# A message layer of a graph network: products of the edge attributes with 256 columns in place of 128, and other PSUM banks for the sums

### Which function is being tuned?

```python
src, dst = edge_index[0], edge_index[1]
m_in = concatenate([h_node[src], h_node[dst], h_edge], axis=-1)     # 53125 x 384
m = silu(m_in @ msg_W1 + msg_b1) @ msg_W2 + msg_b2
agg = segment_sum(m, dst, num_segments=3125)
h_new = silu(concatenate([h_node, agg]) @ upd_W1 + upd_b1) @ upd_W2 + upd_b2
x = layernorm(h_node + h_new)
```

### Which lines change?

The f32 product of each chunk takes 256 columns of the weights, from `msg_e` on (the second 128 are `msg_2`, which lies behind it), and writes 256 columns of a bank; only the first 128 are read. A group so fills two banks in place of one. The sums of ranges, which had the other two, go in this layer to one bank for the sums (the same for every group) and two for the turned sums, and the matmuls of the sums wait for one copy more.

```diff
-        def window_ps(slot):
-            return banks[:, 2 * slot + 1, 0:2 * WIN]
+        def window_ps(slot, halves=2):
+            return banks[:, 2 * slot + 1, 0:2 * WIN] if halves == 2 else psum[:, 5 + slot, 0:WIN]
+
+        def sums_ps(slot, halves):
+            return acc_ps[:, slot if halves == 2 else 0, :]
...
         def pe_window(pe, T, g, j, halves):
             pe.wait_ge(S["oh"], T["oh"] + g + 1)
-            pe.wait_ge(S["win_out"], T["win_out"] + g)
+            pe.wait_ge(S["win_out"], T["win_out"] + g + 2 - halves)
             for c in range(GC):
                 at = (c % 2) * WIN
-                mm = pe.matmul(acc_ps[at:at + WIN, j % 2, 0:halves * D], oh_ring[:, j % OH_SLOTS, c, :],
+                mm = pe.matmul(sums_ps(j % 2, halves)[at:at + WIN, 0:halves * D], oh_ring[:, j % OH_SLOTS, c, :],
                                m_ring[j][:, c, 0:halves * D], start=(c < 2), stop=(c >= 2))
...
+            at_e = WEIGHTS["msg_e"][0]
+            msg_e_wide = w_all[:, at_e:at_e + 2 * D]
...
                 for c in range(GC):
-                    part, edges = banks[:, 2 * (j % 2), c * D:(c + 1) * D], slice(c * D, (c + 1) * D)
-                    pe.matmul(part, e_ring[:, j % E_SLOTS, edges], W("msg_e"), start=True, stop=False)
-                    pe.matmul(part, ohT_ring[:, j % 2, edges], tabd_parts[:, j % 2, 0, :], start=False, stop=False)
+                    at, edges = (c % 2) * 2 * D, slice(c * D, (c + 1) * D)
+                    bank = banks[:, 2 * (j % 2) + c // 2, :]
+                    part = bank[:, at:at + D]
+                    pe.matmul(bank[:, at:at + 2 * D], e_ring[:, j % E_SLOTS, edges], msg_e_wide, start=True, stop=False,
+                              skip_group_check=True)
+                    pe.matmul(part, ohT_ring[:, j % 2, edges], tabd_parts[:, j % 2, 0, :], start=False, stop=False,
+                              skip_group_check=True)
                     mm = pe.matmul(part, ohT_ring[UPPER, j % 2, edges], tabd_parts[UPPER, j % 2, 1, :],
-                                   start=False, stop=True)
+                                   start=False, stop=True, skip_group_check=True)
...
-                dve.tensor_tensor(a, a, banks[:, 2 * (j % 2), :].rearrange("p (c f) -> p c f", f=D),
+                dve.tensor_tensor(a, a, banks[:, 2 * (j % 2):2 * (j % 2) + 2, :].rearrange(
+                    "p b (q f) -> p (b q) f", f=2 * D)[:, :, 0:D],
                                   ALU.add).then_inc(S["pre"], 1)
```

### What does the profiler show before the change?

How to read it: one execution, slowest core, us unless ns; L and a number is a source line. 1 busy time by engine, 2 the same in 40 slices (tenths; PEclk the granted TensorE clock), 3 DMA queues, 4 the chain that set the end, 5 groups by cost and what they waited for, 6 DMA issues and landing times.

```text
span 4885.9 us, 57201 instructions
## 1 busy us (share of the span) xinstructions
PE 2848.9 (58%) x12423; PEld 1720.4 (35%) x12423; DVE 2122.7 (43%) x2953; ACT 1580.8 (32%) x3319; POOL 2137.1 (44%) x2027
## 2 busy tenths in 40 slices
PE   4567947767778433443587433335874433358687
PEld 1123424444444222322354322223543222235343
DVE  8877732332332533333474333335733333357401
ACT  6776022222222222222363222223632222236310
POOL 1005624445441255455464555554645555546100
PEclk8568965555555666777798676667986777779898
DMA  1002024333331355565485565554855655548400
GB/s 54 0 0 85 1 82 121 108 101 103 106 109 37 99 179 185 186 195 193 132 272 167 191 200 186 187 194 138 270 160 186 203 189 181 191 137 270 150 1 14
DMA packets 271497, 679.43 MB, mean 139 GB/s; under 512 B 48481, under 2 KB 81174, under 8 KB 270006
## 3 DMA queue, kind: packets, MB, share of 16 engines
q1 hardware_dynamic: 155574, 332.76, 21.4%
q0 software_dynamic: 73216, 190.95, 13.9%
q10 hardware_dynamic: 42624, 154.70, 8.4%
HBM read 502.27 MB, written 175.94 MB: 139 GB/s over the span
## 4 chain that ended last, share of the span: by engine, by line
PE 32%; another core or an unknown queue 26%; issue 18%; DVE 15%; DVEq 4%; ACT 4%; ACTq 1%; DMA 0%; SPq 0%; POOL 0%; POOLq 0%
PE psum L608 8%; PE psum L741 6%; PE psum L454 6%; DVE acc L1182 4%; PE psum L702 3%; PE psum L496 3%; PE psum L468 3%; DVEq L881 1%; DVE tN L1234 1%; PE psum L704 1%; DVE acc L894 1%; DVEq L398 1%; PE psum L546 1%; DVE tN L1190 1%
## 5 line engine op out<-in xcount | busy, mean ns | idle before, releaser
L741 PE MATMUL psum<-w_all,region 128*128 128x256 f32 x2496 | 844.2, 502 | 1301.8 <-ACT region L1433 757.5
L741 PEld LDWEIGHTS psum<-w_all,region 128*128 128x128 f32 x2496 | 608.7, 254 | 1537.2 <-issue 950.1
L378 POOL DMA_INDIRECT region<-tab,idx_ring x624 | 590.6, 947 | 765.2 <-issue 731.9
L378 POOL DMA_INDIRECT tN<-tab,idx_ring x624 | 590.5, 946 | 392.5 <-ACT idx_ring L373 204.2
L1190 DVE TENSOR_TENSOR region<-region,psum 128x1024 f32<-128x1024 f32 x156 | 190.2, 1220 | 886.2 <-remote 638.6
L1600 POOL TENSOR_TENSOR region<-node_no,dst_rel 128x256 f32<-128x256 f32 x312 | 384.8, 1234 | 322.9 <-ACT region L1477 241.0
L1447 ACT ACTIVATE psum<-region 128x1024 f32<-128x1024 f32 x156 | 160.2, 1027 | 840.4 <-DVE acc L1182 428.4
L1190 DVE TENSOR_TENSOR tN<-tN,psum 128x1024 f32<-128x1024 f32 x156 | 190.2, 1219 | 497.1 <-remote 351.5
L1182 DVE TENSOR_TENSOR acc<-acc,psum 128x1024 f32<-128x1024 f32 x312 | 379.5, 1216 | 51.9 <-issue 27.2
L702 PE MATMUL psum<-w_all,region 128*128 128x128 f32 x832 | 327.8, 494 | 106.2 <-ACT region L1388 62.3
L378 POOL DMA_INDIRECT region<-tabs,idx_ring x208 | 202.1, 972 | 325.2 <-issue 325.2
(11 more groups left out here) (253 smaller groups left out, 4128.0 us busy)
## 6 DMA issues: line engine op xcount, KB each, us to landing
region<-e_t SPq DMA_DIRECT2D x416, 256.0 KB
pre_dram<-region ACTq DMA_DIRECT2D x144, 512.0 KB
pre_dram<-tN ACTq DMA_DIRECT2D x144, 512.0 KB
region<-pre_dram SPq DMA_DIRECT2D x144, 512.0 KB, 4.5
tN<-pre_dram SPq DMA_DIRECT2D x144, 512.0 KB, 4.5
tA<-dst_row SPq DMA_DIRECT2D x78, 256.0 KB
adj_kept<-region SPq DMA_DIRECT2D x5, 2000.0 KB, 15.1
region<-adj_kept SPq DMA_DIRECT2D x5, 2000.0 KB, 17.0
```

The lines of the kernel that those rows point to most:

```text
L378: pool.indirect_dma_start(m_ring[j][:, c, at:at + width], None, table[:, :], bass.IndirectOffsetOnAxis(ap=idx_at(j, k)[:, c:c + 1], axis=0 ...
L741: mm = pe.matmul(banks[:, 2 * (j % 2) + c // 2, (c % 2) * 256:(c % 2) * 256 + 256], e_ring[:, j % E_SLOTS, c * D:(c + 1) * D], W(f"ee{l}") ...
```

### How fast was the old version?

| what | value |
|---|---|
| time before, median of 3 | 4872.59 us (4864.95 to 4885.92) |
| profiled execution, its own time | 4887.2 us |
| span of its profile | 4885.9 us |
| mean granted TensorE clock, whole span | 0.725 |
| busy share PE / DVE / ACT / POOL | 58% / 43% / 32% / 44% |
| products of the attributes, L702, first and last start | 687.6 and 1539.1 us |
| in 1200 to 1300 us: PE / DVE / ACT / POOL busy | 73.33 / 30.87 / 25.49 / 48.45 us |
| in 1200 to 1300 us: granted clock, DMA share | 0.50, 0.38 |

### Faster or slower?

Slower: a run takes 1.3% more time than it did.

The changed kernel takes 4932.88 us (median of 9 runs, 4910.53 to 4941.46), the kernel before 4863.62 us (10 runs). The ratio is 1.0131 with a 95% interval of 1.011 to 1.0153. The text goes by the ratio, 64 us slower; the two medians lie 69 us apart.

A forecast was written before the change was run, and what follows sets the result against it. Outside gather stalls, about half the edge loop's time, TensorE was taken to set the pace. Each of 26 half trips loses 1 us and wins 3 to 4, about 2.3 net, 60 us in all: 4812 us, range 4735 to 4965.

The forecast's parts named there:

- TensorE sets the pace only outside the stalls: Message layer's edge loop: TensorE's group sets the pace outside the gather stalls, in about half of the time.
- The extra columns cost 1.8 us a group at the low clock, 7.5 us in all: Edge loop at clock 0.50: four times 128 more columns add about 1.8 us to a group's 5.67, giving 7.5 us.
- The clock rises in most bursts of work: Edge loop: the denser stream lifts TensorE's clock in most bursts; it falls back in stalls, as in later layers.
- Where it rises, the groups before the next stall win 3 to 4 us: Edge loop, each of 26 half trips of 33 us: groups before the next stall are quicker, 3 to 4 us won.
- The first product after a stall loses 1 us: Edge loop, each half trip: the first product after a stall is still slow, 1 us lost.
- At the full clock a group takes 3.7 us: Edge loop at full clock: the old 5.67 us falls to 2.8, the extra to 0.9, together 3.7 us a group.
- The single bank and the later wait cost nothing: Scatter's wait for the previous copy of the sums: it ends while the next products still run, so nothing is counted.
- The strongest way to the other side: Edge loop's clock stays 0.50: 187 us lost if all exposed, about 90 outside stalls only; about 4960 us; slower 0.35.

### Why was the prediction wrong?

The main cause of the measured outcome: in the message loop the granted clock stays at 0.50 in nearly all places, so the 512 unread columns of a group of edges cost 1.70 us of TensorE (7.37 us a group in place of 5.67), and mainly one group in four is waited for. GpSimd gathers the rows of four groups (a half trip) in one burst, and the group that is waited for is the last one before a burst. While a burst runs, VectorE and ScalarE stand in a stall, TensorE pauses too, and its longer work is hidden there: between 1238 and 1251.2 us in the kernel after VectorE was busy for 0.00 us, ScalarE for 0.00 us and TensorE for 10.73 of 13.2 us. The bursts are 2.16 us farther apart, 34.81 in place of 32.65 us, which makes 50 us over the loop, and the groups behind the last burst add 10. The loop grew by 61 us, the kernel by 64 (ratio 1.0131). With 256 columns in that one group of four alone, the kernel was 46 us above the one that had the new banks and 128 columns throughout, of 65 us for the whole change.

**TensorE sets the pace only outside the stalls.** Right, and more sharply than it was put. In a half trip mainly one group waits for TensorE in a way that lasts. With 256 columns in that group alone (26 groups of 104) the ratio to the kernel before was 1.0079. With 256 columns in the other 78 it was 1.0026, 24 us above the kernel with the new banks alone; its trace shows 14 of these, the other 10 are open.

**The extra columns cost 1.8 us a group at the low clock, 7.5 us in all.** Right: 1.70 and 7.37 us. The four products of the earlier trace rows that it was read from ran at 0.50 for 3.40 of their 3.65 us. In the later layers of the kernel before, from which they come, four such products took 3.78 us where the clock was 0.50 throughout (51 times) and 1.99 us where it was 1.00 (127 times). By stretch (the first line ends 0.25 us before the products do), then on the timeline:

```profile
1873.77:1877.17 3.40, 3.40 (x8) 2.51 (x8) 0.00 (x0) 0.00 (x0) 2.48 (x4) 0.50 0.53 175
1895.47:1899.25 3.78, 3.77 (x8) 2.51 (x8) 0.88 (x1) 0.00 (x0) 0.00 (x0) 0.50 0.16 65
1864.78:1866.77 1.99, 1.99 (x8) 1.43 (x8) 0.00 (x0) 0.00 (x0) 1.69 (x2) 1.00 0.78 268
```

```profile
1864.78 1.99 PE L741 MATMUL psum<-w_all,region 128*128 128x256 f32 x8 [1.81 <-ACT region L1433]
...
1895.47 3.78 PE L741 MATMUL psum<-w_all,region 128*128 128x256 f32 x8 [18.05 <-issue]
```

**The clock rises in most bursts of work.** Wrong; this is the step that failed first. The two readings behind it hold: in the message loop of the kernel before the clock is 0.50 throughout, and in the later layers it rises in the bursts of work and falls back in the pauses. From 1640 to 2270 us TensorE has 11 stretches of 20 to 49 us without a pause of over 5 us, with a mean clock of 0.70 to 0.92, and 11 short ones of under 4 us at 0.50 to 0.54. Three stretches of the kernel before: the message loop, then a burst of 256-column products in a later layer and the pause behind it. After this pause come the products at 1873.77 us, which stand above at 0.50.

```profile
680.00:1570.00 890.00, 635.26 (x2734) 393.93 (x2734) 259.45 (x627) 204.26 (x575) 401.76 (x416) 0.50 0.36 101
...
1849.80:1870.30 20.50, 10.07 (x42) 7.28 (x40) 10.21 (x9) 6.89 (x13) 13.00 (x14) 1.00 0.71 233
1870.50:1873.70 3.20, 0.00 (x0) 0.00 (x0) 1.44 (x2) 1.89 (x4) 2.29 (x4) 0.50 0.84 256
```

That the wide product would bring this into the message loop was the author's estimate. In the changed kernel the clock rose in 5 places of the loop, which has 25 bursts, and after TensorE's next pauses it was back at 0.50. The rises came too late for the group that is waited for, three of them 1.2 to 1.4 us ahead of a burst and two after its start (13.5 and 6.1 us). The wide product (256 columns) did get the clock where TensorE was not interrupted. With three quarters of the gathers left out TensorE worked without a break; with 256 columns the clock went to 1.00 after some 55 us and stayed there for the 400 us from 746 to 1146, with 128 it stayed at 0.50 to the end, and the wide kernel was 136 us faster than the narrow one. So the wide product can have the full clock in this loop, and with all gathers and their stalls it hardly ever does. The length of unbroken work alone does not settle it. In the real loop the five rises came 9 to 28 us after TensorE's last pause of over 1 us, while in another stretch of 33 us (1284 to 1317 us) the clock did not rise. What decides the moment is open. The fall stands in the trace: 1.00 at 955 to 960 us, and 0.50 from 960 us, in a pause of TensorE of 2.44 us.

**Where it rises, the groups before the next stall win 3 to 4 us.** Wrong too, and this would have sunk the forecast even with the clock. Those groups are hidden: VectorE's second addition of products in a half trip comes 22.7 to 23.0 us after the start of its burst in most half trips of the changed kernel, at either clock. Where the clock was 1.00 from 950 to 960 us, the burst began at 951.12 us. The first addition came 2.46 us behind it, in place of the usual 5.27. The second came 22.71 us behind it as ever, and the next burst began at 985.58, 34.46 us after the last, like elsewhere. VectorE's additions, then GpSimd's next burst:

```profile
953.58 0.69 DVE L1142 TENSOR_TENSOR tN<-tN,psum 128x512 f32<-128x512 f32 x1 [1.29 <-PE psum L717]
973.83 0.69 DVE L1142 TENSOR_TENSOR tN<-tN,psum 128x512 f32<-128x512 f32 x1 [12.16 <-remote]
```

```profile
985.58 0.94 POOL L382 DMA_INDIRECT tN<-tabs,idx_ring  x1 [14.69 <-issue]
```

Making three groups of four 1.70 us slower moved the bursts from 32.72 to 33.11 us apart. What cost nearly nothing when it was slower won nearly nothing when it was faster.

**The first product after a stall loses 1 us.** The place was right, as this is the group that is waited for. The size was not: it lost 1.71 us. The prediction's own figure for the extra columns at the low clock was 1.8 us, and it gives no reason for taking 1 us here. 26 times 1.71 us is 44 us of loss where the sum had 60 us of gain.

**At the full clock a group takes 3.7 us.** Too low. The figure was an estimate that halved everything. Where the wide product had 1.00 throughout, with three quarters of the gathers left out, its groups came 4.19 us apart. So a group would win 1.5 us against the 5.67 us of before, and not 2. Between 0.50 and 1.00 the wide group became 1.76 times as fast (7.37 to 4.19 us).

**The single bank and the later wait cost nothing.** Right: with these alone, at 128 columns, the ratio to the kernel before was 0.9982 (0.9968 to 0.9997). The copy of the sums ended while the next products ran, as the prediction took it. In the kernel before, for the sums that end at 1227.29 us, it took 0.25 us up to 1228.04. The next products had started at 1227.70, and the next sums came at 1231.84:

```profile
1227.79 0.25 ACT L461 COPY region<-psum 128x128 f32<-128x128 f32 x1
```

**The strongest way to the other side**, the clock at 0.50 and only the part outside the stalls exposed, was priced at 90 us. It is what happened, at 64 us; about half of the groups were taken as exposed, and it is mainly one in four.

### What carries over to other kernels?

Columns that are to buy a higher clock pay only where the clock in fact rises, and where the work that becomes faster is waited for. The second can be read ahead: mark on the timeline which of a trip's groups starts the next burst. The first could not be read from the trace of before, where the clock is 0.50 in the whole loop; a run with the wide product does show it, by the level that the waited-for group gets. Here the unread columns and the gathers are one question: with a quarter of the gathers the wide product won 136 us, with all of them it lost 64.

### What did the runs show of the hardware?

- A busy TensorE was not enough for the full clock. With f32 products of 128 columns followed by bf16 ones, and three quarters of the gathers left out, it was busy for 570.00 us of the 570 from 700 to 1270 us, and the granted clock stayed at 0.50. With 256 columns, also busy throughout, it rose from 0.50 to 1.00 between 745 and 750 us, after 55 us of unbroken work. With all gathers it rose in five places of the loop, 9 to 28 us after TensorE's last pause of over 1 us, and stayed at 0.50 in a stretch of 33 us. In the same loop with 128 columns it rose nowhere (0.50 from 680 to 1570 us in the kernel before, and from 688.8 to 1543.4 us with the new banks).
- The stalls went with the gathers, though the DMA engines were little used in them: at 960 to 965 us of the kernel after the DMA share was 0.21, at 52 GB/s. With 16 gathers in a burst, 20 us long, VectorE's second addition of a half trip came 22.8 us after its start; with 4 in a burst additions were 5.67 us apart (median at each position). What exactly VectorE, TensorE and ScalarE wait for in a stall the trace does not name, and it was not tried.
